# A two-layer graph network: padding sets and steps left out, first source numbers of layer 1 copied ahead, its sums cleared in parts

## The edit

The number of sets that hold any edge (806) and of steps (403) is worked out, and the loops of all engines end there. In layer 1 the last step is half a turn, so GpSimd, ScalarE and SyncE get a last turn outside the loop. The two first copies of source numbers stand ahead of the memsets, and `aggT` is cleared in four parts, one behind the first shares and three behind the shares of the first turn.

```diff
+PAD_SETS = (EDGES_P - N_EDGES) // (UNIT * P)
+REAL_SETS = SETS - PAD_SETS
+REAL_STEPS = -(-N_EDGES // (P * TS))
...
@@ attend: sync, gpsimd, vector, tensor, scalar
-            for n in range(SETS):
+            for n in range(REAL_SETS):
...
-                for n in range(k * CHUNK_SETS, (k + 1) * CHUNK_SETS):
+                for n in range(k * CHUNK_SETS, min((k + 1) * CHUNK_SETS, REAL_SETS)):
...
-            bend(SETS - 1)
-            shares(SETS - 1)
-            add(SETS - 2)
-            add(SETS - 1)
+            bend(REAL_SETS - 1)
+            shares(REAL_SETS - 1)
+            add(REAL_SETS - 2)
+            add(REAL_SETS - 1)
...
-                pe.wait_ge(added, final_from(u) if u < NODE_STEPS - 1 else SETS)
+                pe.wait_ge(added, final_from(u) if u < NODE_STEPS - 1 else REAL_SETS)
...
@@ convolve
-        TURNS = STEPS // 2
-        UNITS = TURNS * 4
+        TURNS = (REAL_STEPS + 1) // 2
+        assert REAL_STEPS % 2
...
-            with sp.Fori(1, TURNS) as it:
+            with sp.Fori(1, TURNS - 1) as it:
                 for q in range(2):
                     sp.wait_ge(hid_done, it * 4 + 2 * q - 2)
                     load(it, q)
+            sp.wait_ge(hid_done, (TURNS - 1) * 4 - 2)
+            load(TURNS - 1, 0)
...
-            def turn(it, first):
-                for q in range(2):
+            def turn(it, first, end):
+                for q in range(1 if end else 2):
                     gate(pool, c, ids_ready, it * 2 + q + 1)
...
-            turn(0, True)
-            with pool.Fori(1, TURNS) as it:
-                turn(it, False)
+            turn(0, True, False)
+            with pool.Fori(1, TURNS - 1) as it:
+                turn(it, False, False)
+            turn(TURNS - 1, False, True)
...
+            take(0, 0)
+            take(1, 1)
             nc.vector.memset(w1_half[0][:], 0.0)
             nc.vector.memset(w1_half[1][:], 0.0).then_inc(halves_set, 1)
             nc.vector.memset(ones[:], 1.0)
             nc.vector.memset(b2_parts[:], 0.0).then_inc(pre, 1)
-            nc.vector.memset(aggT[:], 0.0).then_inc(added, 1)
             dve.wait_ge(weights_in, 48)
...
+            def clear(part):
+
+                cols = slice(part * (NODES_P // 4), (part + 1) * (NODES_P // 4))
+                last = nc.vector.memset(aggT[:, cols], 0.0)
+                if part == 3:
+                    last.then_inc(added, 1)
+
-            def turn(it, first, last_turn):
-                for j in range(4):
+            def turn(it, first, end):
+                for j in range(2 if end else 4):
                     n, r = it * 4 + j, j // 2
                     dve.wait_ge(filtered, n + 1)
                     dve.wait_ge(gathered[j], it * (16 * UNIT) + 16 * UNIT)
                     reached(dve, summed, n - 1)
                     nc.vector.tensor_tensor(msg[j % 2][:], ps_f[j][:], h_src[r][:, (j % 2) * UNIT:(j % 2 + 1) * UNIT],
                                             ALU.mult).then_inc(msg_ready, 1)
-                    if not (last_turn and j == 3):
+                    if not (end and j == 1):
                         shares(n + 1, (j + 1) % 4, it * 2 + r + 1 if j % 2 else None)
+                    if first and j < 3:
+                        clear(j + 1)
                     if j % 2 == 0 and not (first and j == 0):
                         add(it * 2 + r - 1, 1 - r)
-                    if j % 2 and not last_turn:
+                    if j % 2 and not end:
                         dve.wait_ge(share_ready, n + 1)
                         take(it * 2 + r + 2, r)
 
-            take(0, 0)
-            take(1, 1)
             shares(0, 0, 0)
+            clear(0)
             turn(0, True, False)
             with dve.Fori(1, TURNS - 1) as it:
                 turn(it, False, False)
             turn(TURNS - 1, False, True)
-            add(STEPS - 1, 1)
+            add(REAL_STEPS - 1, 0)
...
```

More of the change, by code:

```diff
@@ L807, in _ @@
                     next(step, None)
-            sums(SETS - 1)
+            sums(REAL_SETS - 1)
             for _ in step:
@@ L926, in _ @@
                 next(step, None)
-            grow(SETS - 1)
+            grow(REAL_SETS - 1)
             for _ in step:
@@ L1404, in filters, with turn @@
                 last.then_inc(filtered, 1)
-            def turn(it, first, last_turn):
-                for j in range(4):
+            def turn(it, first, end):
+                for j in range(2 if end else 4):
                     n, r = it * 4 + j, j // 2
-                    if not (last_turn and j >= 2):
+                    if not end:
                         hidden(n + 2, (j + 2) % 4, it + (1 if j < 2 else 2))
-                    if not (last_turn and j == 3):
+                    if not (end and j == 1):
                         filters(n + 1, (j + 1) % 4)
@@ L1441, in turn @@
                     nc.scalar.activation(hid[j % 2][:], ps_hid[j % 2][:], ACT.Tanh, bias=b1_sb[:, 0:1]).then_inc(hid_ready, 1)
-            turn(0, True)
-            with act.Fori(1, TURNS) as it:
-                turn(it, False)
+            turn(0, True, False)
+            with act.Fori(1, TURNS - 1) as it:
+                turn(it, False, False)
+            turn(TURNS - 1, False, True)
 def convolve_any(nc, c, src_all, dst, weight, attr, w1, b1, w2, b2, h1, tables, landed):
```

## The computation

```python
# 12500 nodes x 128, 412500 edges (src, dst), sorted by dst
def _L0_gnn_ref(node_states, edges, kernel, kernel_attention):
    src, dst = (edges[:, 0], edges[:, 1])
    h = node_states @ kernel
    e_feat = jnp.concatenate([h[src], h[dst]], axis=-1)
    logits = jax.nn.leaky_relu((e_feat @ kernel_attention)[:, 0], negative_slope=0.2)
    scores = jnp.exp(jnp.clip(logits, -2.0, 2.0))
    denom = jax.ops.segment_sum(scores, src, num_segments=n_nodes)
    alpha = scores / denom[src]
    return jax.ops.segment_sum(h[dst] * alpha[:, None], src, num_segments=n_nodes)

def _L1_gnn_ref(x, edge_index, edge_weight, edge_attr, W_f1, b_f1, W_f2, b_f2, W_in, W_out, b_out, W_lin, b_lin):
    src, dst = edge_index
    C = 0.5 * (jnp.cos(edge_weight * (jnp.pi / CUTOFF)) + 1.0)
    Wf = jnp.tanh(edge_attr @ W_f1 + b_f1) @ W_f2 + b_f2
    Wf = Wf * C[:, None]
    h = x @ W_in
    msg = h[src] * Wf
    agg = jax.ops.segment_sum(msg, dst, num_segments=n_nodes)
    return jnp.tanh(agg @ W_out + b_out) @ W_lin + b_lin

x = _layernorm(x + _L0_gnn_ref(x, edge_index_t, L0_gnn_kernel, L0_gnn_kernel_attention))
x = _layernorm(x + _L1_gnn_ref(x, edge_index, edge_weight, edge_attr_50, ...))
```

## Where the time went without the edit

| | |
|---|---|
| median of 3 runs | 8541.55 us |
| profiled execution | 8540.12 us |
| its span | 8538.4 us |
| GpSimd busy | 6174.1 us, 72% |
| TensorE busy (matmul) | 6438.4 us, 75% |
| VectorE busy | 3680.6 us, 43% |
| ScalarE busy | 2514.4 us, 29% |
| granted TensorE clock, 340 to 4000 us | 0.52 to 0.53 of full |
| granted TensorE clock, 4560 to 8400 us | 0.85 of full |

### Its profile

One profiled execution on the slowest core, in us unless ns is written; L12 is line 12 of the kernel. 1 busy time (PEld: TensorE's weight loads), 2 busy tenths in 40 slices (PEclk: granted clock), 3 DMA queues, 4 the chain that ended last, 5 costly groups with the idle time before them and its releaser, 6 DMA issues. The chain is left out here.

```text
span 8538.4 us, 118059 instructions
## 1 busy us (share of the span) xinstructions
PE 6438.4 (75%) x32272; PEld 5436.1 (64%) x32272; DVE 3680.6 (43%) x10459; ACT 2514.4 (29%) x6486; POOL 6174.1 (72%) x6503
## 2 busy tenths in 40 slices
PE   3577777777777777888878777777877778778786
PEld 2577776777677776777756656555656556556564
DVE  8655545555455554333333333333333333333334
ACT  1344444444444443444421111111111111111112
POOL 1577777777777777777757777777777777777774
PEclk7555555555555555555568888888888888888887
DMA  3233333333333333333322222222222222222223
GB/s 93 48 63 63 63 63 63 63 63 63 62 63 63 63 62 64 82 82 82 82 68 78 80 78 78 80 78 78 79 79 78 79 78 78 80 78 78 79 78 94
DMA packets 463591, 624.36 MB, mean 73 GB/s; under 512 B 229122, under 2 KB 305544, under 8 KB 462742
## 3 DMA queue, kind: packets, MB, share of 16 engines
q0 software_dynamic: 206848, 429.00, 21.9%
q1 hardware_dynamic: 218074, 172.14, 8.4%
q10 hardware_dynamic: 38332, 19.47, 0.8%
HBM read 594.22 MB, written 25.90 MB: 73 GB/s over the span
## 5 line engine op out<-in xcount | busy, mean ns | idle before, releaser
L412 POOL DMA_INDIRECT at_rows_all<-hv,dst_i x3232 | 3059.8, 947 | 1226.0 <-issue 971.2
L1313 POOL DMA_INDIRECT co_h_src<-h,co_src_i x3232 | 3059.6, 947 | 1047.4 <-issue 956.8
L745 PE MATMUL at_ps_agg<-at_shares_uw,at_rows_all 128*128 128x80 f32 x6464 | 1564.9, 422 | 976.4 <-DVE at_shares_uw L537 975.0
L745 PEld LDWEIGHTS at_ps_agg<-at_shares_uw,at_rows_all 128*128 128x128 f32 x6464 | 1414.7, 323 | 1115.7 <-DVE at_shares_uw L537 1099.9
L1369 DVE TENSOR_TENSOR co_msg<-co_ps_f,co_h_src 128x512 f32<-128x512 f32 x808 | 558.8, 692 | 2651.4 <-issue 1410.0
L1418 PE MATMUL co_ps_agg<-co_share,co_msg 128*128 128x64 f32 x6464 | 975.6, 300 | 835.6 <-DVE co_msg L1369 834.8
L1441 ACT ACTIVATE co_hid<-co_ps_hid,co_b_sb 128x512 f32<-128x512 f32 x808 | 555.0, 687 | 3487.8 <-PE co_ps_hid L1395 3487.8
L848 ACT ACTIVATE at_ps_z<-at_shares_uw,at_rows_all 128x80 f32<-128x80 f32 x3232 | 873.8, 316 | 2270.2 <-DMA at_rows_all<-hv,dst_i 1746.1
L747 PE MATMUL at_ps_agg<-at_shares_uw,at_ones 128*128 128x80 f32 x6464 | 1501.5, 412 | 0.0
L1418 PEld LDWEIGHTS co_ps_agg<-co_share,co_msg 128*128 128x128 f32 x6464 | 885.4, 212 | 943.5 <-DVE co_msg L1369 492.9
L1403 PEld LDWEIGHTS co_ps_f<-co_w_sb,co_hid 128*128 128x128 f32 x6464 | 1197.1, 231 | 430.3 <-issue 368.0
(11 more groups left out here) (160 smaller groups left out, 3049.4 us busy)
## 6 DMA issues: line engine op xcount, KB each, us to landing
co_at<-in_attr SPq DMA_DIRECT2D x404, 256.0 KB
at_rows_all<-hv,dst_i POOLq DMA_INDIRECT x3232
co_h_src<-h,co_src_i POOLq DMA_INDIRECT x3232
at_shares_uw<-u_d SPq DMA_DIRECT2D x808, 40.0 KB, 2.9
hv<-at_rows_all ACTq DMA_DIRECT2D x14, 458.5 KB, 5.6
at_rows_all<-in_xT SPq DMA_DIRECT2D x14, 448.0 KB, 4.5
at_keys<-in_x SPq DMA_DIRECT2D x14, 448.0 KB
x<-at_sign_row ACTq DMA_DIRECT2D x14, 448.0 KB, 3.1
```

The source lines that it names most:

```text
L412: pool.indirect_dma_start(rows[j][:, t, :], None, hv[:, :], bass.IndirectOffsetOnAxis(e["dst_i"][:, n * UNIT + t:n * UNIT + t + 1], 0)).th ...
L745: nc.tensor.matmul(sums_of[q][:, 0], rows[j][:, t, 0:D], share[q][:, t, :], start=t == 0, stop=t == UNIT - 1)
L1313: pool.indirect_dma_start(h_src[q][:, t, :], None, h1[:, :], bass.IndirectOffsetOnAxis(src_i[q][:, t:t + 1], 0)).then_inc(gathered[2 * q + ...
```

## Forecast, written ahead of the run

GpSimd's row gathers, one every 1.251 us, were taken to bound both layers. Layer 0's 8, the last step's 9 and the start of layer 1's 14 sum to 31 us off 8541.55: 8510 us predicted, between 8501 and 8521.

## On the chip

The edit hardly moved the run time (-0.41%).

The changed kernel took 8507.44 us (median of 6 runs, 8504.15 to 8509.57), the kernel before 8542.22 us (6 runs, 8540.7 to 8544.62): 34.8 us less, a ratio of 0.9959 with a 95% interval of 0.9948 to 0.997. The profiled spans are 8502.4 us and 8538.4 us, 36.0 us apart.

What follows compares the result with a forecast made beforehand.

Steps and rivals of the forecast that it cites:

- Layer 0: End of layer 0: two sets left out are eight gathers, 10.0 us; 8 kept, as an update's closing steps move behind.
- The last step of layer 1: End of layer 1: one step left out is another eight gathers, 10.0 us, of which the forecast takes 9.
- the work behind the last gather stays: End of layer 1: what follows the last gather was said to remain as before when one step is left out.
- The start of layer 1: First source numbers copied first: first gather 17.3 us earlier, near 4358.2; 3 us return before the third step, 14 kept.
- Clearings that hold up gathers: Start of layer 1: clearings holding up gathers beside them could take at most 10.5 us back, giving 8521 us.
- a pace 1% longer: Both layers: rewritten loops or moved code stretch the gathers' pace, 81 us lost against 31 won, 8592 us; slower: chance 0.03.

## Looking back

### Why the prediction was right

The forecast was 8510 us and the time 8507.44 us, 34.8 us off where the sum had 31, and the mechanism held: GpSimd's gathers set the pace of both layers, one start every 1.251 us before and after, so that whatever starts them earlier or leaves some out comes off the end. The main cause of the 34.8 us is in two shares. Leaving out the padding alone (16 gathers of 6464, and the slow landing of their rows) took 24.6 us off, ratio 0.9971 (0.9959 to 0.9982); copying the first source numbers early and clearing in parts alone took 11.7 us off, ratio 0.9986 (0.9976 to 0.9995). They add up to the whole within their intervals. Of the 24.6 us, 2.6 are probably a pause of VectorE that the trace of that kernel lacks, and not the padding; that one trace, with the gathers at the same median as before, is only 19.3 us shorter. Of the 5 us by which the traces' difference, 36.0 us, exceeds the sum of 31, 2.2 are in layer 0, 1.7 ahead of the first load of the finish, which makes the output, and 1.0, not explained, behind it.

**Layer 0, forecast 8 of 10.0 us: right in size.** VectorE's first instruction of layer 1 moved from 4357.07 to 4346.90 us, 10.2 us, in the trace of the changed kernel. In the traces of five other kernels that leave out the same two sets, with gathers at 944 or 945 ns, it moved by 5.7 to 8.7 us, so one trace doesn't give this term to better than some 2 us. The steps of the update before the last did move behind the last set, as said, and from the last gather to that instruction it took 46.3 to 49.0 us instead of 45.4: 0.8 to 3.6 us went back, with the forecast at 2. That the last set's rows landed sooner, 2.9 us after their last gather started where the padding's set had taken 6.3 us, helped little: with the padding kept and its numbers spread over 16 rows, rows landed after 2.8 us and the way to layer 1 took 44.7 us, 0.8 us less than before.

**The last step of layer 1, forecast 9 of 10.0 us: right in size, in part by luck, and one sentence wrong.** From first to last gather layer 1 became 7.9 us shorter, 9.0 us without the 1.06 us wait at the third step. But no run shows the microsecond that the forecast took off for GpSimd's last turn, which now lies outside its loop: that turn's first gather started 1.24 us behind the one before it, the usual distance. The missing microsecond is the pace: 1.2517 us from start to start, where it had been 1.2514. And "the work behind the last gather stays" failed: from the last gather to the finish's first load it took 9.92 us instead of 11.65, 1.7 us less that the forecast lacked. With the padding kept and its edges' numbers spread over 16 rows in place of one, the last message came 2.53 us after the last gather instead of 6.70; so gathers that read one row 128 times land later, and this padding lay exactly at both ends. Not all of it is time: of those 4.2 us the finish's first load kept 1.1 us. What brought the other 0.6 of the 1.7 us is open.

**The start of layer 1, forecast 17.3 us earlier and 3 us back, 14 kept: right in sum, both terms some 2 us too large for one reason.** The first gather came 15.2 us earlier and 1.06 us came back at the third step, 14.1 us. The missing 2 us are GpSimd's own entry: with its first two steps reading their numbers where they lay, and so waiting for no copy at all, the first gather still started 3.19 us after VectorE's first instruction, 3.25 us in the changed kernel, where the forecast had 1.1. Copying earlier than that brings nothing. The later entry did no harm, because the third step waits for its own source numbers whichever way the first two went: their copy came 23.1 us after VectorE's first instruction, with the forecast near 24, and as much as the first gather came late, the wait became shorter.

**Clearings that hold up gathers, forecast as at most 10.5 us back: it did not happen in the changed kernel, but it can.** In the changed kernel every gather beside a quarter clearing took 0.94 us. With one memset of 10.51 us between the small memsets and the cast of the bias `b2` to bf16, one gather took 10.46 us, and so 9.5 us of the 15 won at the start were lost. With a memset of one column put between that long memset and the cast, no gather was held; with four quarters in its place only the gather beside the last, next to the cast, was, for 4.02 us; and with the long memset behind the first shares none was. So in these runs it is neither the clearing nor its length but the cast right behind it that holds the gather, until 0.82 us after the cast's own end. The Trainium skill, in "SBUF — State Buffer", section "Who interferes with whom", says that VectorE and GpSimd share one pair of ports as an exclusive lock, that casts can take it and that VectorE instructions with at most one SBUF input, outside the two-port modes, don't. The trace agrees as far as the memsets go (0.94 us beside 10.51 us of clearing); that a cast still waiting behind another instruction keeps GpSimd out is what the runs here show and the page does not say. That the ports are the way it happens is argued from that page, not shown. It is open why the copies of source numbers that stand behind the third quarter hold nothing, and the cast does.

**The way it could have ended slower, a pace 1% longer:** the gathers' median stayed at 944 ns in the changed kernel, and nothing of it was seen.

### What to carry to other kernels

Where one engine issues gathers at a fixed pace, its first start, its count and what lands behind its last one are the whole time: put what its first instruction needs ahead of all else, but look for the engine's own entry, here 3.2 us, below which nothing is won. Padding costs more than its share when it all names one row and lies at the end; if it can't be left out, spreading its numbers may help a little (1.1 us at the last gathers here). A long VectorE memset beside GpSimd's gathers is harmless or costs most of its length according to what is queued right behind it, so try its place before cutting it into parts.

### What the runs showed of the hardware that had not been expected

- A gather whose 128 numbers name one row lands late: the message behind the last four gathers of layer 1 came 6.70 us after the last one's start with one row, 2.53 us with 16 rows, while GpSimd's time for issuing one stayed at 0.94 to 0.95 us.
- A cast of 1 x 128 elements, 0.15 us of work, that waited behind a memset held one gather for 10.46 us or 4.02 us, until 0.82 us after the cast; with a 0.06 us memset between them, none.
- Some VectorE instructions hold a gather without any memset. In layer 0 a TENSOR_TENSOR of 3.52 us on two arrays of 128 x 3232 ran beside a gather of 3.55 us in the kernel before and of 3.58 us in the changed one (the lines below). Both gathers ended 0.81 to 0.82 us behind it, as the held gathers of layer 1 did behind the cast:

```profile
3383.44 3.52 DVE L599 TENSOR_TENSOR out_f<-out_f,at_keys 128x3232 f32<-128x3232 int32 x1
3384.19 3.58 POOL L415 DMA_INDIRECT at_rows_all<-hv,dst_i  x1 [0.30 <-issue]
```

- VectorE's idle time right ahead of a long memset goes with the memset's size: 2.56 us ahead of the clearing of all sums (10.51 us) wherever it stood, 0.60 us ahead of most quarters (2.67 us), 13.07 and 3.27 us together, four to one like their columns. So it is probably part of the memset, whose record starts late.
- Another pause of VectorE among its first instructions of layer 1 is explained by nothing that the profile shows, and its place moves with the program: 2.60 us ahead of the fourth memset in the kernel before, 2.79 us ahead of the second copy of source numbers in the kernel with the start changed alone, and none in the kernel with the padding alone left out.
- The first load of the finish comes about 10 us after the last gather even where the last message came 4 us earlier (10.58 us with the spread padding); in all seven kernels without the padding it comes after 9.90 to 9.92 us. What holds it is not in the profile and was not tried.
